# Score products on the 32 rows of their head and on halves of 64 rows, in place of zero-filled copies of the queries

**Trace summary.** The page is one execution under the profiler, slowest core; times in us unless marked ns, Lnnn a source line. Parts: engine busy times, 40 slices in busy tenths (PEclk is TensorE's granted clock), DMA queues, the critical chain, the costliest instruction groups (busy, mean ns, idle before and its releaser), DMA issues.

```text
span 1113.2 us, 17125 instructions
## 1 busy us (share of the span) xinstructions
PE 921.1 (83%) x5122; PEld 497.7 (45%) x5123; DVE 730.9 (66%) x1867; ACT 486.3 (44%) x914; POOL 428.3 (38%) x285
## 2 busy tenths in 40 slices
PE   4635799898988988898988898899989888963996
PEld 1322354345434543364435443454345334323996
DVE  3446789398837884778567865787489648513443
ACT  2003046714671358126721674066506645632663
POOL 3516502742274136513462247223742322011655
PEclk9867899999999999989998999899999999985998
DMA  2000000000100010002000100011000000035442
GB/s 75 1 15 2 1 2 18 1 1 9 50 1 1 1 55 1 1 1 56 1 0 1 48 8 0 1 34 22 0 2 33 8 0 16 26 139 161 112 129 64
DMA packets 25564, 30.61 MB, mean 27 GB/s; under 512 B 4595, under 2 KB 20872, under 8 KB 25504
## 3 DMA queue, kind: packets, MB, share of 16 engines
q1 hardware_dynamic: 21600, 20.74, 6.8%
q0 software_dynamic: 3328, 8.41, 2.0%
q10 hardware_dynamic: 576, 0.79, 0.2%
HBM read 19.19 MB, written 10.73 MB: 27 GB/s over the span
## 4 chain that ended last, share of the span: by engine, by line
PE 39%; DVE 24%; issue 21%; POOL 9%; ACT 4%; POOLq 0%; DVEq 0%; DMA 0%; ACTq 0%; SPq 0%
DVE negmax L1428 10%; PE bank L841 8%; PE bank L1059 6%; PE bank L1020 5%; PE bank L1044 5%; PE bank L949 4%; PE bank L862 4%; POOL out L655 3%; PE bank L824 3%; DVE scores_m L1243 3%; DVE stats L1192 2%; DVE norm L1213 2%; ACT exps L761 1%; DVE rot L1284 1%; PE bank L888 1%
## 5 line engine op out<-in xcount | busy, mean ns | idle before, releaser
L761 ACT ACTIVATE exps<-bank 128x512 f32<-128x512 f32 x512 | 294.3, 597 | 261.3 <-PE bank L1044 255.7
L1428 DVE TENSOR_REDUCE negmax<-bank 128x1 f32<-128x512 f32 x512 | 341.4, 682 | 44.5 <-PE bank L1020 34.2
L1020 PE MATMUL bank<-kq_parts,q_quads 128*128 128x512 f32 x512 | 248.0, 491 | 66.2 <-DVE negmax L1428 61.8
L1044 PE MATMUL bank<-q_quads,kq_parts 128*128 128x512 f32 x512 | 252.6, 503 | 13.1 <-ACT exps L761 12.9
L1020 PEld LDWEIGHTS bank<-kq_parts,q_quads 128*128 128x128 f32 x512 | 97.7, 191 | 236.9 <-DVE negmax L1428 200.3
L535 POOL TENSOR_TENSOR rstd<-vareps,minus_half 128x4 f32<-128x4 f32 x40 | 40.7, 1019 | 375.6 <-DVE vareps L1206 375.6
L565 POOL TENSOR_TENSOR q_quads<-kq_parts,table 128x2048 fp32r<-128x2048 f32 x32 | 120.8, 3776 | 93.9 <-DVE kq_parts L1328 93.9
L841 PE MATMUL bank<-q_blocks,kT 128*128 128x512 f32 x256 | 142.0, 642 | 10.1 <-POOL q_blocks L543 7.3
L543 POOL TENSOR_TENSOR q_blocks<-qT,table 128x2048 f32<-128x2048 f32 x32 | 115.2, 3609 | 81.4 <-PE bank L841 75.2
L1059 PE MATMUL bank<-exps,vones 128*32 128x512 f32 x1024 | 136.8, 607 | 10.7 <-ACT yT L766 10.7
L1044 PEld LDWEIGHTS bank<-q_quads,kq_parts 128*128 128x128 f32 x512 | 95.8, 189 | 85.5 <-ACT exps L761 61.1
(11 more groups left out here) (165 smaller groups left out, 1108.2 us busy)
## 6 DMA issues: line engine op xcount, KB each, us to landing
q_blocks<-slots SPq DMA_DIRECT2D x40, 192.5 KB, 2.5
x<-in_x SPq DMA_DIRECT2D x8, 256.0 KB, 8.5
rows<-modulation SPq DMA_DIRECT2D x8, 256.0 KB, 8.4
q_quads<-shiftT SPq DMA_DIRECT2D x128, 4.0 KB
exps<-in_w SPq DMA_DIRECT2D x1, 2048.0 KB, 9.0
mod_bc<-modulation SPq DMA_DIRECT2D x8, 192.0 KB, 3.1
slots<-q_blocks SPq DMA_DIRECT2D x5, 192.5 KB, 5.7
slots<-q_blocks ACTq DMA_DIRECT2D x4, 192.5 KB, 5.5
```

Source lines behind the costliest of these rows:

```text
L761: nc.scalar.activation(exps[:, w % EXP_RING, j, :], bank[:, 2 + m % 2, :], ACT.Exp, scale=SCALE)\
L1020: mm(bank[:, a % 2, :], tile(q_quads[:, g, j], t), k_part(g), start=True, stop=True)\
L1044: mm(bank[:, 2 + m % 2, :], tile(k_part(g), t), q_quads[:, g, j], start=True, stop=True).then_inc(s2_mm, 1)
L1428: V.tensor_reduce(negmax[:, g, j, t:t + 1], bank[:, a % 2, :], AX, ALU.max, negate=True)\
```

**Timings so far.**

| | us |
|---|---|
| time, median of 3 runs | 1116.68 (1115.01 to 1116.95) |
| the profiled execution: its time | 1115.37 |
| its span in the trace | 1113.2 |
| TensorE (PE) busy | 921.1 (83%) |
| TensorE weight loads (PEld) busy | 497.7 (45%) |
| VectorE (DVE) busy | 730.9 (66%) |
| ScalarE (ACT) busy | 486.3 (44%) |
| GpSimd (POOL) busy | 428.3 (38%) |

**Task.**

```python
# linear attention (HEADS = 16, HD = 8)
q = rope(split(silu(x @ Wq))); k = rope(split(silu(x @ Wk))); v = split(x @ Wv)
energy = einsum('bhnd,bhmd->bhnm', q, k) * tril(ones((n, n)))
out = einsum('bhnm,bhmd->bhnd', energy, v)
gate = sigmoid(x @ Wg1 @ Wg2); out = layernorm(out * gate) @ Wo
...
# softmax attention of the second block
q, k, v = heads(layernorm(h) @ w_qkv)
attn = softmax(einsum('bhnd,bhmd->bhnm', q, k) / sqrt(8), axis=-1)
x = x + einsum('bhnm,bhmd->bhnd', attn, v) @ w_proj
x = x + moe_mlp(layernorm(x))            # 8 experts, one for each token
```

**Change tried.** The softmax score products contract over the 32 partitions of one head, directly on `kq_parts`; `q_quads` and its building on GpSimd are gone, and the shift rows are stored by DMA into `kq_parts`. The order of the maximum tiles is changed from head-by-head to one where neighbouring tiles belong to different heads, and it is offset by two heads from the shifted tiles of the same slot. Linear attention contracts over 64 partitions (8 heads); `q_blocks` holds 8 heads per partition half, all four chunks at once. A unit is now two products, one on each half, into banks 6 and 7, followed by one mask operation over both banks; there are two units a chunk in place of four and a state product. The state product moves into `attend`, behind its other products, and its mask and sum into `gate`.

```diff
-CHUNK_AT, UNIT_AT, ATTEND_AT = (85, 93, 14, 22), (0, 1, 2, 4, 6), (94, 15, 23, 31)
+CHUNK_AT, UNIT_AT, ATTEND_AT = (85, 93, 14, 22), (0, 3), (94, 15, 23, 31)
-UNITS = 19
+UNITS = 8
...
-    put("head_mask", p[:, None] // HD == np.arange(HEADS)[None, :])
+    put("half_mask", p[:, None] % (P // 2) // HD == np.arange(HEADS // 2)[None, :])
...
-        q_blocks = sb("q_blocks", [P, 2, HEADS, P])
+        q_blocks = sb("q_blocks", [P, NT, HEADS // 2, P])
-        q_quads = sb("q_quads", [P, HG, HJ, S], F32R)
...
+        def max_head(a):
+            return a // (HJ * NT), a // HJ % NT, (a + HJ // 2) % HJ
...
-                        sp.dma_start(q_quads[r:r + 2, g, j, :].bitcast(F32),
+                        sp.dma_start(kq_parts[r:r + 2, 2 * g + 1, :].bitcast(F32),
...
# GpSimd
-                if c < 2:
+                if c == 0:
                     pool.wait_ge(qT_ready, row + 1)
-                else:
-                    pool.wait_ge(unit_mm, row * UNITS + 5 * (c - 1))
+                    if not is_row(row, 0):
+                        pool.wait_ge(unit_mm, row * UNITS)
-                nc.gpsimd.tensor_tensor(q_blocks[:, c % 2], qT[:, c * P:(c + 1) * P].unsqueeze(1)
-                                        .broadcast_to([P, HEADS, P]),
-                                        const("head_mask").unsqueeze(2).broadcast_to([P, HEADS, P]), ALU.mult)\
+                nc.gpsimd.tensor_tensor(q_blocks[:, c], qT[:, c * P:(c + 1) * P].unsqueeze(1)
+                                        .broadcast_to([P, HEADS // 2, P]),
+                                        const("half_mask").unsqueeze(2).broadcast_to([P, HEADS // 2, P]), ALU.mult)\
                     .then_inc(blocks_ready, 1)
...
-                    for c in range(3):
+                    for c in range(NT):
                         query_blocks(ahead, c)
...
# TensorE
             def unit(row, c, n):
-                u = 5 * c + (n if c < NT - 1 or n == 0 else n - 1)
-                if u >= 2:
-                    pe.wait_ge(unit_taken, row * UNITS + u - 1)
+                u = 2 * c + n
+                if u >= 1:
+                    pe.wait_ge(unit_taken, row * UNITS + u)
                 elif not is_row(row, 0):
                     pe.wait_ge(parts_ready, (row - 1) * 2 * HG + KEYS_67)
...
+                for half in range(2):
+                    on = slice(half * P // 2, (half + 1) * P // 2)
+                    last = mm(bank[:, 6 + half, :].rearrange("p (h n) -> p h n", n=P), tile(kT[on, :], c),
+                              q_blocks[on, c, HJ * n:HJ * (n + 1), :], start=True, stop=True)
                 last.then_inc(unit_mm, 1)
             def attend(row, c, core):
...
+                if c < NT - 1:
+                    last = mm(bank[:, 5, P:2 * P], rot[:, c, P:2 * P], v[:, c, :], start=True, stop=True)
                 last.then_inc(attn_mm, 1)
...
-            def k_part(g):
-                return kq_parts[:, 2 * g, :]
+            def head_rows(part, g, j):
+                return kq_parts[QR * j:QR * (j + 1), 2 * g + part, :]
...
-                if j == t == 0:
-                    pe.wait_ge(quads_ready, i * HG + g + 1)
+                if a % (HJ * NT) == 0:
+                    pe.wait_ge(parts_ready, i * 2 * HG + 2 * g + 2)
...
-                mm(bank[:, a % 2, :], tile(q_quads[:, g, j], t), k_part(g), start=True, stop=True)\
+                mm(bank[:, a % 2, :], tile(head_rows(1, g, j), t), head_rows(0, g, j), start=True, stop=True)\
                     .then_inc(max_mm, 1)
...
-                mm(bank[:, 2 + m % 2, :], tile(k_part(g), t), q_quads[:, g, j],
+                mm(bank[:, 2 + m % 2, :], tile(head_rows(0, g, j), t), head_rows(1, g, j),
                    start=True, stop=True).then_inc(s2_mm, 1)
...
# VectorE, take_unit
-                V.tensor_tensor(scores_m[:, c % 2, max(n - 1, 0)],
-                                bank[:, 6 + u % 2, :].rearrange("p (h n) -> p h n", n=P),
-                                const("causal").unsqueeze(1).broadcast_to([P, 4, P]), ALU.mult)\
+                V.tensor_tensor(scores_m[:, c % 2].rearrange("p (a b) j n -> p b a j n", b=2)[:, n],
+                                bank[:, 6:8, :].rearrange("p a (j n) -> p a j n", n=P),
+                                const("causal").unsqueeze(1).unsqueeze(1).broadcast_to([P, 2, HJ, P]), ALU.mult)\
                     .then_inc(unit_taken, 1)
...
# VectorE, gate
+                if c < NT - 1:
+                    V.tensor_tensor(state[:, c, :], bank[:, 5, P:2 * P], const("blockdiag"), ALU.mult)\
+                        .then_inc(state_masked, 1)
+                if 1 <= c < NT - 1:
+                    dve.wait_ge(state_masked, row * (NT - 1) + c + 1)
+                    V.tensor_tensor(state[:, c, :], state[:, c, :], state[:, c - 1, :], ALU.add)\
+                        .then_inc(state_ready, 1)
```

More of the change, by code:

```diff
@@ L99 @@
 _at = 0
-for _name, _n in (("ident", P), ("causal", P), ("blockdiag", P), ("head_mask", HEADS), ("cos", 4 * HD),
-                  ("sin", 4 * HD), ("k_sel", 3), ("q_sel", 3), ("quad_mask", HJ), ("rank", E), ("ones", P),
+for _name, _n in (("ident", P), ("causal", P), ("blockdiag", P), ("half_mask", HEADS // 2), ("cos", 4 * HD),
+                  ("sin", 4 * HD), ("k_sel", 3), ("q_sel", 3), ("rank", E), ("ones", P),
                   ("tile_starts", TILES), ("slot_tiles", SLOT_TILES), ("upto", E * E), ("tokens", TILES),
@@ L133, in constants @@
     put("q_sel", np.stack([np.choose(block, [1, -1, 1, 0]), np.choose(block, [0, 1, 0, 0]), 0 * p], -1))
-    put("quad_mask", p[:, None] // QR == np.arange(HJ)[None, :])
     put("rank", np.broadcast_to(np.arange(E) - E, (P, E)))
@@ L217, in build @@
         w2 = wide[:, E * HID:2 * E * HID].rearrange("p (e t n) -> p e t n", e=E, t=HT)
-        q_blocks = sb("q_blocks", [P, 2, HEADS, P])
+        q_blocks = sb("q_blocks", [P, NT, HEADS // 2, P])
         spare = q_blocks[:, :, :, :].rearrange("p c h n -> p (c h n)")
-        scores_m = sb("scores_m", [P, 2, 4, 4, P])
+        scores_m = sb("scores_m", [P, 2, HG, HJ, P])
         state = sb("state", [P, 3, P])
@@ L319, in build @@
         unit_taken = sem("unit_taken")
+        state_masked = sem("state_masked")
         state_ready = sem("state_ready")
@@ L331, in build @@
         parts_ready = sem("parts_ready")
-        quads_ready = sem("quads_ready")
         max_mm = sem("max_mm")
@@ L560, in modulate @@
                     .then_inc(h_ready, 1)
[L562 to L568, removed]
             def cross(row):
@@ L601, in softmax_row @@
             def softmax_row(before, after, ahead):
-                if after is not None:
-                    query_blocks(after, 3)
                 if before is not None:
@@ L618, in softmax_row @@
                     rsqrt(var_ready, rstd_ready, ahead * LNS + LN_X + 1)
-                if after is not None:
-                    query_quads(after, 0)
-                    query_quads(after, 1)
                 if ahead is not None:
                     cross(ahead)
-                if after is not None:
-                    query_quads(after, 2)
-                if ahead is not None:
-                    for c in range(3):
+                    for c in range(NT):
                         query_blocks(ahead, c)
-                if after is not None:
-                    query_quads(after, 3)
             rsqrt(var_ready, rstd_ready, 1)
@@ L827, in unit @@
             def unit(row, c, n):
-                u = 5 * c + (n if c < NT - 1 or n == 0 else n - 1)
-                if u >= 2:
-                    pe.wait_ge(unit_taken, row * UNITS + u - 1)
+                u = 2 * c + n
+                if u >= 1:
+                    pe.wait_ge(unit_taken, row * UNITS + u)
                 elif not is_row(row, 0):
                     pe.wait_ge(parts_ready, (row - 1) * 2 * HG + KEYS_67)
[L834 to L842, removed]
+                if n == 0:
+                    pe.wait_ge(blocks_ready, row * NT + c + 1)
+                for half in range(2):
+                    on = slice(half * P // 2, (half + 1) * P // 2)
+                    last = mm(bank[:, 6 + half, :].rearrange("p (h n) -> p h n", n=P), tile(kT[on, :], c),
+                              q_blocks[on, c, HJ * n:HJ * (n + 1), :], start=True, stop=True)
                 last.then_inc(unit_mm, 1)
@@ L852, in attend @@
                     pe.wait_ge(shiftT_ready, core * HG + 1)
-                if c >= 2:
+                if c == 1:
+                    pe.wait_ge(state_masked, row * (NT - 1) + 1)
+                elif c >= 2:
                     pe.wait_ge(state_ready, row * (NT - 2) + c - 1)
-                pe.wait_ge(unit_taken, row * UNITS + min(5 * (c + 1), UNITS))
+                pe.wait_ge(unit_taken, row * UNITS + 2 * (c + 1))
                 if c >= 1:
@@ L862, in attend @@
                         last = mm(bank[QR * q:QR * (q + 1), 5, 0:P], v_heads[:, c, q, QR * n:QR * (n + 1)],
```

(32 more changed lines are left out.)

**Predicted.** No single engine was taken to bound the steady part. Linear products 45 us, softmax products 28 and state sums 10 made 83 us; 20% off left 66 us less, about 1050 us, range 1008 to 1090.

**Effect.** The kernel now needs 14.9% more time.

| | before | after |
|---|---|---|
| time, median | 1116.74 us (1115.01 to 1116.95, 4 runs) | 1283.63 us (1278.91 to 1284.98, 4 runs) |
| span of the profiled execution | 1113.2 us | 1277.1 us |
| mean granted clock of TensorE | 0.942 | 0.728 |
| chain of waits: TensorE / VectorE / issue | 39% / 24% / 21% | 60% / 10% / 18% |

The change makes the kernel slower by the ratio 1.1491 (95% interval 1.1459 to 1.1522), where 1050 us had been forecast. A run over 1.5% longer than the fastest of the same kernel counts as slow and is left out of that kernel's time.

A forecast was written before the change was run, and what follows sets the result against it.

The forecast's parts named there:

- A quarter of the softmax products' 111 us goes, 28 us: Softmax score products (L1020, L1044): where one directly follows another on other rows, one is hidden; a quarter of 111 us, 28 us.
- The clock, named as the way to the other side: TensorE, idle more, gets its lower clock; a quarter of 1,024 softmax products slow, 59 us more, near 1175 us; slower: 0.06.
- Half of the linear products' 89 us, and 10 us for the state sums: Linear products (L841) run halves side by side, some 45 us less; 16 VectorE state sums meet less GpSimd work, 10 us.
- 55 us less a fifth: 20% off the gains, as shorter products hand the chain to VectorE's maxima and issue, and the second linear unit waits.
- The GpSimd copies are off the chain: Vanishing GpSimd copies (L565, 3.8 us each) are mostly off the chain, only 9% of which is GpSimd; given nothing.
- The linear unit has one pair of banks: Linear attention: the second unit waits for a mask over both banks; part of the reason for taking 20% off.

**Why the prediction was wrong.**

**The outcome and its cause.** The kernel went from 1116.7 to 1283.6 us. With the softmax score products on all 128 rows, and nothing else different but a factor in the shift (so that each tile holds the sum over four heads), it took 1074.5 us. So the 32-row products cost 209 us. They do so in two ways that feed each other.

First, every switch between a product on 32 rows and one on all rows holds TensorE up, since the next weights are not loaded ahead. At full clock a 32-row product behind a product of another kind holds the chain of waits for 0.42 us in place of 0.23, and the pair of key products behind it for 1.05 in place of 0.86: 0.19 us for each switch. A pair of kernels confirms it: 1,024 small products ahead of the score products made the kernel take 1116.0 us when they had 128 rows and 1442.9 us when they had 32, 327 us for 2,048 switches, 0.16 us each with what they do to the clock. The changed kernel's 1,024 products stand in 363 groups among others, so it makes 726 switches. In 225 of these the neighbour is a group of products of 128 rows and 32 columns, where the kernel before paid for a switch already (below). The other 501, at 0.19 us, make 95 us at full clock if all lie on the chain, an estimate, and more at the lower clock.

Second, the granted clock falls from 0.942 to 0.728, and every product pays: eight weighted-value products held the chain for 1.07 us at full clock and 1.86 us at half. A kernel with 64-row products and nearly as many switches took 1198.5 us at a clock of 0.827, 124 us over 128 rows; the last 85 us to 32 rows came with a further fall of the clock, which followed the rows and not the number of switches alone; why it does is not shown. With the products of two slots together, 222 switches fewer, the 32-row kernel took 1244.9 us at 0.758, though the same order made the 128-row kernel 48 us slower. How the 209 us divide exactly stays open, since the switches lower the clock too (0.943 to 0.837 with the small products).

The Trainium skill ("TensorEngine Tiling (Array Packing)", Key Properties) says that going over to another tiling mode, and not just to another tile, drains TensorE. The traces agree: 0.19 us at full clock for each switch between 32 and 128 rows. The same page (Available Configurations) lists tiles of 128x128 and 128x32 under one heading, "No Row Tiling". By the trace before, going between these two costs as well, in both directions (chain of waits, then order of time; L1059 are the 128x32 weighted values):

```profile
509.18 0.23 PE bank L1044
509.41 1.00 PE bank L1059 x8
510.41 0.42 PE bank L1020
510.83 0.23 PE bank L1044
...
508.94 0.47 PE L1044 MATMUL bank<-q_quads,kq_parts 128*128 128x512 f32 x1
509.34 0.16 PEld L1059 LDWEIGHTS bank<-exps,vones 128*32 128x32 f32 x8 [0.24 <-issue]
```

The group's weights are loaded only 0.40 us after the product ahead began, as late as behind a 32-row product (0.42), and the product behind the group holds the chain for 0.42 us in place of 0.23. What the way in costs is part of the group's own 1.00 us. In the changed kernel, at full clock, the group holds 0.99 to 1.07 us behind a 32-row product, and the 32-row product behind it 0.42: no more than before. So the 225 switches at such groups are not new.

**"A quarter of the softmax products' 111 us goes, 28 us": the step that failed.** The prediction held that the products hide each other where they adjoin, and that 128-row products between them "hide nothing". The first is true: four start within 0.01 us and take 0.79 us together. The second left out the price: the neighbours do not only hide nothing, each switch to or from one of them costs 0.19 us at full clock, a term that the prediction put at nothing. The two kinds of products rose from about 111 to 243 us of the chain; the softmax part, added to the linear part, cost 206 us instead of gaining 28.

**The clock, named as the way to the other side.** The prediction gave it 1175 us and a small chance, and priced a quarter of the softmax products at the lower clock, 59 us. The clock did fall to its lower level, for 54% of the span (a mean of 0.728 between the levels 0.5 and 1) against 12% before, but all products in those stretches paid, and the switches came on top. This way had the right sign, and was too small by 109 us, for it held the products alone and not the switches between them. It also supposed that products on fewer rows don't overlap, and they do. The trace before had no product on fewer rows, but it had one change of tiling whose price could be read, the 0.42 us behind the weighted values; that ought to have put a price in the sum, or widened the range.

**"Half of the linear products' 89 us, and 10 us for the state sums": right, somewhat large.** With the linear part alone the kernel took 1078.0 us, 38.1 us less, where 55 us less a fifth, 44 us, was forecast for it. Its 64-row products held 65 us of the chain instead of 89, a gain of 24 where 45 was forecast; here, too, the groups of halves stand between products on all rows. The state sums fell from 1.58 to 0.29 us, about as forecast (1.2 us less). The 1.58 us (a mean over 400 to 850 us) mixes two kinds. In the trace before, eight of the sixteen sums began while GpSimd was writing a copy of the queries, and each ended 0.15 us after that copy did, so that seven took 2.86 to 2.97 us and one 1.19; the other eight took 0.29:

```profile
459.83 3.60 POOL L565 TENSOR_TENSOR q_quads<-kq_parts,table 128x2048 fp32r<-128x2048 f32 x1
460.72 2.86 DVE L1238 TENSOR_TENSOR state<-state 128x128 f32<-128x128 f32 x1
```

With the linear part alone the copies of the softmax part are still there, but no sum falls beside one, and the sums take 0.29 us (one 0.45). So it is where the sum stands, and not only how much GpSimd does. How much of the 38 us is due to it stays open.

**"The GpSimd copies are off the chain": right.** The 128-row kernel without softmax copies and the one with the linear change alone, with them, differ by 3.4 us (1074.5 and 1078.0); they differ in the order of the maximum tiles as well.

**"The linear unit has one pair of banks": no great loss.** Both kernels near 1075 us have that wait; no run took it away alone.

**What to carry to other kernels.**

Products on fewer rows pay where many stand together; put singly between products on all rows they pay two switches each, here 0.38 us at full clock for a product that by itself holds the chain for 0.23. Before tiling rows, count the groups, not the products, and look in the trace for what a change of tiling costs already. Then look at the granted clock, for its fall makes everything else slower; TensorE's busy share does not show it (83% before and 84% after, at clocks of 0.942 and 0.728). A zero-filled copy that is off the chain can be cheaper than the product it simplifies.

**What was not expected of the hardware.**

- A switch between 32 and 128 rows costs 0.19 us at full clock, and 0.16 us on average over a kernel with 2,048 more of them; the switches lower the granted clock by themselves, from 0.943 to 0.837.
- The clock followed the rows of products that were otherwise in the same order or nearly so: 0.942 with 128 rows, 0.827 with 64, 0.728 with 32. With six more products behind each score product of the last sequence it rose there from 0.50 to 1.00, after 43 us.
- One sum of 128x128 on VectorE took 2.86 us when it began while GpSimd was writing a copy, and 0.29 us otherwise.
